# Layer norms from a covariance or on ScalarE, signals per tile, and zero products in TensorE's waits

### What is the reference?

```python
x = x + _layernorm(_L0_attn_ref(_layernorm(x), ...))   # a: linear attention, 16 heads, 32 exponential features
x = x + _layernorm(_L0_ffn_ref(_layernorm(x), ...))    # b: sigmoid(xr @ W_r.T) * (square(relu(xk @ W_k.T)) @ W_v.T)
x = x + _layernorm(_L1_attn_ref(_layernorm(x), ...))   # c: h_t = lam_t * h_(t-1) + Bu_t; y = h @ Wc.T + u * Dp
x = x + _layernorm(_L1_ffn_ref(_layernorm(x), ...))    # x: 8 experts of 176 channels, best 2, and one shared of 352
```

### What was edited?

For block 0 (`MOMENTS`) the inner norms of b, c and the router no longer look at the sum `xres + y * r`: variance and mean of the sum are put together from those of the two parts and their covariance, which VectorE takes with one operation per tile while the root of the output norm is under way. For blocks 1 to 3 (`ON_ACT`) the inputs of b and the router keep the mean of the norm before (the outputs added have mean zero), and ScalarE sums the squares; c keeps `bn_stats`. `ln_stats`, `ln_in` and `ln_add` signal each tile singly, and their readers wait per tile. Eleven pairs of products of zeros (`keep_clock_pe`) are put into TensorE's list, three near the start, one ahead of the first keys, seven between the heads and stage c. Banks and the order of the calls on all engines are set anew; the expert products are the same.

```diff
+        MOMENTS, ON_ACT = (0,), (1, 2, 3)
+        cov, known, need = (sb(n, [P, 3, NT]) for n in ("cov", "known", "need"))
+        in_b.mean = lambda i: (in_a if i // TC in MOMENTS + ON_ACT else in_b).mv[:, i, 0:1]
+        in_r.mean = lambda i: (in_c if i // TC in MOMENTS + ON_ACT else in_r).mv[:, i, 0:1]
...
+        def keep_clock_pe(pe, i):
+            k = BANK["hot", i]
+            take_free(pe, k)
+            for _ in range(2):
+                pe.matmul(banks[k][:, :], zeros[:, 0:P], zeros[:, :], start=True, stop=True)
...
-        def ln_stats(dve, ln, n, tiles, src):
+        def ln_stats(dve, ln, n, tiles, src, ready=None):
             for i in tiles:
-                ins = dve.bn_stats(ln.st[:, i, :], src(i))
-            ins.then_inc(ln.seen, 1)
-            dve.wait_ge(ln.seen, n + 1)
+                if ready is not None:
+                    after(dve, ready, i + 1)
+                dve.bn_stats(ln.st[:, i, :], src(i)).then_inc(ln.seen, 1)
             for i in tiles:
+                dve.wait_ge(ln.seen, i + 1 - TC * elsewhere(ln, n))
                 ins = dve.bn_aggr(ln.mv[:, i, :], ln.st[:, i, :])
             ins.then_inc(ln.agg, 1)
...
+        def ln_cov(dve, st, before, out, tiles, y, eps):
+            n = MOMENTS.index(tiles[0] // TC)
+            s = slice(tiles[0], tiles[-1] + 1)
+            after(dve, out.agg, tiles[0] // TC + 1)
+            for i in tiles:
+                ins = dve.scalar_tensor_tensor(out=xn[:, i, :], in0=xres[:, i, :], scalar=before.mean(i), in1=y(i),
+                                               op0=ALU.subtract, op1=ALU.mult, accum_out=cov[:, st, i:i + 1])
+            ins.then_inc(s_cov[st], 1)
+            old = need[:, st - 1, s] if st else before.mv[:, s, 1]
+            dve.tensor_scalar(known[:, st, s], old, 1.0 if st else 1.0 + eps, None, ALU.add)
+            dve.wait_ge(s_cov[st], 3 * n + 1)
+            dve.tensor_scalar(cov[:, st, s], cov[:, st, s], 2.0 / D, None, ALU.mult).then_inc(s_cov[st], 1)
+
+        def ln_need(dve, st, out, tiles, eps):
+            n = MOMENTS.index(tiles[0] // TC)
+            s = slice(tiles[0], tiles[-1] + 1)
+            dve.wait_ge(out.root, tiles[0] // TC + 1)
+            dve.wait_ge(s_cov[st], 3 * n + 2)
+            dve.scalar_tensor_tensor(out=cov[:, st, s], in0=out.r[:, s], scalar=-eps, in1=cov[:, st, s],
+                                     op0=ALU.mult, op1=ALU.add).then_inc(s_cov[st], 1)
+            dve.wait_ge(s_cov[st], 3 * n + 3)
+            for i in tiles:
+                ins = dve.scalar_tensor_tensor(out=need[:, st, i:i + 1], in0=cov[:, st, i:i + 1], scalar=out.r[:, i:i + 1],
+                                               in1=known[:, st, i:i + 1], op0=ALU.mult, op1=ALU.add)
+            ins.then_inc(s_need[st], 1)
+
+        def ln_power(pool, st, ln, tiles):
+            s = slice(tiles[0], tiles[-1] + 1)
+            pool.wait_ge(s_need[st], MOMENTS.index(tiles[0] // TC) + 1)
+            pool.tensor_tensor(ln.r[:, s], need[:, st, s], mhalf[:, s], ALU.pow).then_inc(ln.root, 1)
...
+        def ln_variance(act, ln, w, ready, tiles):
+            act.wait_ge(s_negm[w], ON_ACT.index(tiles[0] // TC) + 1)
+            for i in tiles:
+                act.wait_ge(ready, i + 1)
+                ins = act.activation(yb[:, i, :], xres[:, i, :], ACT.Square, bias=negm[:, w, i:i + 1], scale=D ** -0.5,
+                                     accum_out=ln.mv[:, i, 1:2])
+            ins.then_inc(ln.agg, 1)
...
         @block.tensor
...
             a_heads_pe(pe, 0)
+            keep_clock_pe(pe, 9)
+            keep_clock_pe(pe, 7)
             a_heads_pe(pe, 1)
             a_out_pe(pe, 0)
             a_queries_pe(pe, 1)
+            keep_clock_pe(pe, 8)
             a_out_pe(pe, 1)
+            keep_clock_pe(pe, 4)
             a_heads_pe(pe, 2)
             b_transpose_pe(pe, 0)
             b_key_pe(pe, 0)
             b_gate_pe(pe, 0)
             b_value_pe(pe, 0)
+            keep_clock_pe(pe, 10)
+            a_heads_pe(pe, 3)
             a_out_pe(pe, 2)
-            a_heads_pe(pe, 3)
             b_transpose_pe(pe, 1)
             b_key_pe(pe, 1)
             a_out_pe(pe, 3)
             b_gate_pe(pe, 1)
             b_value_pe(pe, 1)
+            keep_clock_pe(pe, 6)
+            keep_clock_pe(pe, 5)
             c_transpose_pe(pe, 0)
```

More of the change, by code:

```diff
@@ L214, in __init__ @@
                 self.done = sem(n + "_done")
+                self.mean = lambda i: self.mv[:, i, 0:1]
         in_a, in_b, in_c, in_r = (Norm(n) for n in ("in_a", "in_b", "in_c", "in_r"))
         out_a, out_b, out_c, out_x = (Norm(n) for n in ("out_a", "out_b", "out_c", "out_x"))
+        MOMENTS, ON_ACT = (0,), (1, 2, 3)
+        cov, known, need = (sb(n, [P, 3, NT]) for n in ("cov", "known", "need"))
+        negm = sb("negm", [P, 2, NT])
+        c_mean = sem("c_mean")
+        s_cov, s_need, s_negm = ([sem(f"{n}{i}") for i in range(3)] for n in ("s_cov", "s_need", "s_negm"))
+        in_b.mean = lambda i: (in_a if i // TC in MOMENTS + ON_ACT else in_b).mv[:, i, 0:1]
+        in_r.mean = lambda i: (in_c if i // TC in MOMENTS + ON_ACT else in_r).mv[:, i, 0:1]
         a_t, a_xt = sem("a_t"), sem("a_xt")
@@ L257, in take, with take_free @@
             emptied[k] = ((reader, n),)
+        def take_free(pe, k):
+            for s, m in emptied.get(k, ()):
+                after(pe, s, m)
+        def keep_clock_pe(pe, i):
[3 more added lines that the diff above has]
+                pe.matmul(banks[k][:, :], zeros[:, 0:P], zeros[:, :], start=True, stop=True)
         def block_a(t, a):
@@ L272, in tiles_c, with skipped, elsewhere @@
             return range(c * TC, (c + 1) * TC)
-        def ln_stats(dve, ln, n, tiles, src):
+        def skipped(n):
+            return len([c for c in MOMENTS if c < n])
+        def elsewhere(ln, n):
+            if ln not in (in_b, in_c, in_r):
+                return 0
+            return len([c for c in MOMENTS + (ON_ACT if ln is not in_c else ()) if c < n])
+        def ln_stats(dve, ln, n, tiles, src, ready=None):
             for i in tiles:
-                ins = dve.bn_stats(ln.st[:, i, :], src(i))
-            ins.then_inc(ln.seen, 1)
-            dve.wait_ge(ln.seen, n + 1)
+                if ready is not None:
+                    after(dve, ready, i + 1)
+                dve.bn_stats(ln.st[:, i, :], src(i)).then_inc(ln.seen, 1)
             for i in tiles:
+                dve.wait_ge(ln.seen, i + 1 - TC * elsewhere(ln, n))
                 ins = dve.bn_aggr(ln.mv[:, i, :], ln.st[:, i, :])
@@ L418, in a_root_pool @@
             ln_root(pool, in_a, c, tiles_c(c))
+            if c in ON_ACT:
+                ln_minus_mean(pool, 0, in_a, tiles_c(c))
         def a_in_dve(dve, c):
@@ L600, in a_out_pe @@
             after(pe, a_o, c + 1)
-            take(pe, k, out_a.done, c + 1)
+            take(pe, k, out_a.done, (c + 1) * TC)
             for q, i in enumerate(tiles_c(c)):
@@ L747, in c_skip_pe @@
             after(pe, c_xt, c + 1)
-            take(pe, k, out_c.done, c + 1)
+            take(pe, k, out_c.done, (c + 1) * TC)
             for q, i in enumerate(tiles_c(c)):
@@ L957, in x_transpose_pe @@
             after(pe, x_y, b + 1)
-            take(pe, k, out_x.done, x_blocks_c(b))
+            take(pe, k, out_x.done, x_blocks_c(b) * TC)
             for q in range(XBLOCKS[b][1]):
@@ L989, in x_add_dve, with b_cov_dve, b_need_dve, b_power_pool @@
             ln_add(dve, out_x, c, tiles_c(c), lambda i: x_tile(b, i))
+        def b_cov_dve(dve, c):
+            ln_cov(dve, 0, in_a, out_a, tiles_c(c), lambda i: tile(banks[BANK["ya", c]], i % TC), LN_EPS)
+        def b_need_dve(dve, c):
+            ln_need(dve, 0, out_a, tiles_c(c), LN_EPS)
+        def b_power_pool(pool, c):
+            ln_power(pool, 0, in_b, tiles_c(c))
+        def c_cov_dve(dve, c):
+            dve.wait_ge(b_y, c + 1)
+            after(dve, b_t, c + 1)
+            ln_cov(dve, 1, in_b, out_b, tiles_c(c), lambda i: yb[:, i, :], 4 * LN_EPS)
+        def c_need_dve(dve, c):
+            s = slice(c * TC, (c + 1) * TC)
+            ln_need(dve, 1, out_b, tiles_c(c), 4 * LN_EPS)
+            for i in tiles_c(c):
+                ins = dve.scalar_tensor_tensor(out=in_c.mv[:, i, 0:1], in0=out_b.mv[:, i, 0:1], scalar=out_b.r[:, i:i + 1],
+                                               in1=in_b.mean(i), op0=ALU.mult, op1=ALU.add)
+            ins.then_inc(c_mean, 1)
+        def c_power_pool(pool, c):
+            ln_power(pool, 1, in_c, tiles_c(c))
+            if c in ON_ACT:
+                ln_minus_mean(pool, 1, in_c, tiles_c(c))
+        def r_cov_dve(dve, c):
+            after(dve, c_t, c + 1)
+            ln_cov(dve, 2, in_c, out_c, tiles_c(c), lambda i: tile(banks[BANK["yc", c]], i % TC), LN_EPS)
+        def r_need_dve(dve, c):
+            ln_need(dve, 2, out_c, tiles_c(c), LN_EPS)
+        def r_power_pool(pool, c):
+            ln_power(pool, 2, in_r, tiles_c(c))
+        def b_variance_act(act, c):
```

(136 more changed lines are left out.)

259 lines of the change are left out of this document (120 added, 139 removed), and 29 rows, old and new, of the table BANK.

### What does the profiler show before the change?

The page is one execution under the profiler, slowest core; times in us unless marked ns, Lnnn a source line. Parts: engine busy times, 40 slices in busy tenths (PEclk is TensorE's granted clock), DMA queues, the critical chain, the costliest instruction groups (busy, mean ns, idle before and its releaser), DMA issues.

```text
span 146.0 us, 2689 instructions; the slowest of 8 cores (142.9 to 146.0 us)
## 1 busy us (share of the span) xinstructions
PE 128.4 (88%) x938; PEld 94.5 (65%) x938; DVE 92.1 (63%) x317; ACT 59.5 (41%) x169; POOL 81.8 (56%) x120
## 2 busy tenths in 40 slices
PE   6978589996669876789999999999999999999950
PEld 2354188644228654579999988887777576699940
DVE  2655780059865799787999949985477314743601
ACT  4033239970622343528464531454632124336220
POOL 0540000382792358972758897920499949497911
PEclk9999999999965999999999999999999999999996
DMA  5899991000000000000000000000000000010201
GB/s 90 219 175 318 347 314 44 4 0 7 0 2 0 0 2 4 0 0 0 2 4 0 0 0 0 0 4 2 0 0 0 0 0 4 0 38 0 72 0 36
DMA packets 2717, 6.17 MB, mean 42 GB/s; under 512 B 272, under 2 KB 1296, under 8 KB 2704
## 3 DMA queue, kind: packets, MB, share of 16 engines
q1 hardware_dynamic: 2704, 6.01, 14.6%
HBM read 5.49 MB, written 0.52 MB: 41 GB/s over the span
## 4 chain that ended last, share of the span: by engine, by line
PE 67%; DVE 11%; DMA 7%; POOL 3%; SPq 3%; ACT 3%; issue 2%; POOLq 1%; DVEq 0%; ACTq 0%
PE bank L946 17%; PE bank L907 9%; PE bank L910 9%; PE bank L908 9%; DMA mats_sb<-mats 7%; PE bank L500 3%; PE bank L560 3%; DVE den L591 2%; DVE xres L314 2%; PE bank L322 2%; PE bank L521 2%; PE bank L960 1%; ACT qphi L567 1%; PE bank L583 1%; PE bank L525 1%
## 5 line engine op out<-in xcount | busy, mean ns | idle before, releaser
L924 DVE TENSOR_TENSOR kphi<-bank,wg_st 128x256 f32<-128x256 f32 (+3 forms) x42 | 21.1, 508 | 18.8 <-PE bank L910 10.4
L933 POOL TENSOR_TENSOR kphi<-kphi,wu_st 128x256 f32<-128x256 f32 (+1 forms) x33 | 29.5, 918 | 3.8 <-ACT wu_st L873 2.3
L916 ACT ACTIVATE wg_st<-bank 128x256 f32<-128x256 f32 (+3 forms) x42 | 19.1, 455 | 29.1 <-PE bank L910 28.3
L946 PE MATMUL bank<-kphi,wd_sb 128*128 128x256 f32 (+3 forms) x84 | 29.2, 450 | 0.0
L907 PE MATMUL bank<-xh,wg_lo 128*128 128x256 f32 (+3 forms) x42 | 18.1, 430 | 0.0
L907 PE MATMUL bank<-xh,wu_lo 128*128 128x256 f32 (+3 forms) x42 | 17.0, 404 | 0.0
L946 PEld LDWEIGHTS bank<-kphi,wd_sb 128*128 128x128 f32 (+1 forms) x84 | 14.3, 190 | 3.1 <-issue 1.4
L409 POOL TENSOR_TENSOR wg_lo<-wg_st,wg_hi 128x440 fp32r<-128x440 f32 x4 | 4.4, 1131 | 17.0 <-ACT wg_hi L403 17.0
L827 POOL TENSOR_TENSOR ew<-euler,ew 128x16 f32<-128x16 f32 x4 | 11.6, 2901 | 3.8 <-DVE ew L820 3.8
L910 PE MATMUL bank<-xl,wg_hi 128*128 128x256 f32 (+3 forms) x42 | 13.5, 321 | 0.0
L908 PE MATMUL bank<-xh,wu_hi 128*128 128x256 f32 (+3 forms) x42 | 13.4, 319 | 0.0
(11 more groups left out here) (162 smaller groups left out, 276.4 us busy)
## 6 DMA issues: line engine op xcount, KB each, us to landing
cos_sin<-rope SPq DMA_DIRECT2D x2, 512.0 KB, 9.7
wd_sb<-wd SPq DMA_DIRECT2D x1, 896.0 KB, 14.4
wg_st<-wg SPq DMA_DIRECT2D x1, 880.0 KB, 11.8
wu_st<-wu SPq DMA_DIRECT2D x1, 880.0 KB, 13.0
xres<-x SPq DMA_DIRECT2D x4, 128.0 KB, 3.8
out<-xres SPq DMA_DIRECT2D x4, 128.0 KB, 1.7
wqkv_sb<-wqkv SPq DMA_DIRECT2D x1, 320.0 KB, 5.0
mats_sb<-mats SPq DMA_DIRECT2D x1, 320.0 KB, 10.2
```

The lines of the kernel that those rows point to most:

```text
L916: act.activation(sil[0:m, n % SIL_RING, 0:x_wide(b)], banks[hidden_bank(b, k, 0)][0:m, 0:x_wide(b)], ACT.Silu).then_inc(x_sil, 1)
L924: dve.tensor_tensor(gc[0:m, n % GU_RING, 0:x_wide(b)], banks[hidden_bank(b, k, 1)][0:m, 0:x_wide(b)], sil[0:m, n % SIL_RING, 0:x_wide(b)], ...
L933: pool.tensor_tensor(z, z, cw[:, x_cols(b)], ALU.mult).then_inc(x_gc, 1)
L946: pe.matmul(banks[Y_BANK][:, 0:x_wide(b)], wd_sb[0:m, j, :], gc[0:m, n % GU_RING, 0:x_wide(b)], start=(k == 0), stop=(k == NJ - 1)).then_i ...
```

### What were the times without the change?

| what | value |
|---|---|
| median of three runs | 146.81 us (146.42 to 147.85) |
| the profiled execution | 147.81 us; span of its slowest core 146.0 us (others from 142.9 us) |
| TensorE matmul | 128.4 us (88%), 938 instructions |
| VectorE | 92.1 us (63%), 317 instructions |
| ScalarE | 59.5 us (41%), 169 instructions |
| GpSimd | 81.8 us (56%), 120 instructions |
| chain that ended last | TensorE 67%, VectorE 11%, DMA 7%, GpSimd 3%, ScalarE 3% |
| L290, a square with its sum on ScalarE | 277 ns, and 198 ns for the read of the sum |
| mean granted clock of TensorE by core | 0.955 to 0.979 |

### What was expected?

The prediction took the chain up to the first expert product, then the nearly unbroken TensorE expert stretch, to set the end. Terms: 2.4 + 1.0 + 0.6 + 0.3 - 0.8 = 3.5 us gained, giving 143.3 us, range 140.0 to 146.9.

### Faster or slower?

Faster: a run takes 3.6% less time than it did.

The kernel after takes 142.23 us (median, lowest 142.06, highest 144.81, where one core has a span of 143.0 us), the kernel before beside it 147.33 us: ratio 0.964, 95% interval 0.959 to 0.969. In the profiled execution the spans of the eight cores lie between 139.5 and 140.3 us, before between 142.9 and 146.0 us; the median core gains 4.5 us (144.35 to 139.85). When the unchanged kernel after was measured again, nearly all its cores were at a granted clock of 0.81 from about 14 us to the end, and it took 158.8 us; what follows compares cores that were at the upper level of 2.4 GHz.

The account below looks back on a forecast made before the run.

Parts of the forecast that it names:

- The change pays by what it brings the first expert product forward: Start of the expert stretch, 66.53 us before: the gain equals how much earlier that product starts; what follows keeps its length.
- The zero products hold the clock and give back 2.4 us: TensorE, 39 to 48 us: zero products in the waits keep the clock at its full level; 2.4 us come back.
- VectorE's stretch 1.0 us: Chain from 48 to 58 us: input statistics of blocks 2 and 3 go to ScalarE, half paid back by covariance; 1.0 us.
- The router's chain 0.6 us: Ahead of the first expert product: router statistics and epsilon leave the chain, some 0.5 us of short operations enter; 0.6 us.
- signals per tile 0.3 us: Signalling each tile singly starts a transpose about 0.3 us earlier.
- Less 0.8 us for overruns, the zeros at 0.44 us each: Zero products overrunning their waits and more ScalarE work give back 0.8 us; 0.44 us each was used for the slower case.
- The change only reorders the expert products: From the first expert product at 66.53 us to the end: only reordered, so that stretch and the 5 us behind keep their length.
- the slower kernel that overruns would have made: Clock falls anyway, eleven zero pairs (9.7 us) overrun their waits by a third: about 148.1 us; slower by over 1%: 0.10.

### Why the forecast held in direction and range, and where its sum was off

The measured outcome, 5.1 us less (147.33 to 142.23 us) and 4.5 us on the median core (spans of 144.35 and 139.85 us), has one main cause: the new norms and the new order of the instructions (with its banks) together bring the first expert product forward by 4.0 us, of which 1.9 us come from a clock that no longer falls. Without a single zero product they keep 3.75 of the 4.5 us (20 core spans at the upper clock level, median 140.6 us). Neither pays alone: with the new norms and the zeros in the old order the kernel took 147.29 us, ratio 0.998; with the old norms and the zeros in the new order the cores at the upper level had a median of 144.8 us.

On the median core the 4.5 us are 0.75 us up to the first keys product, 0.4 us from there to the first transpose of b, 1.9 us from there to the first product of c, 0.95 us from there to the first expert product, and 0.5 us behind it. The 1.9 us are the held clock: the stretch takes 11.8 us in the kernel after; in the kernel before it took 11.9 and 11.8 us on the two cores whose clock stayed at 1.00 (2.4 GHz), and 13.5 to 13.9 us on the six whose clock fell.

- *The forecast was 143.3 us in a range of 140.0 to 146.9, faster by over 1% at 0.74.* The time is in the range. The sum was 3.5 us of gain against 5.1. That it came this near is in part luck: one term that shows no gain and two gains that the sum did not have offset each other, as the next points say.
- *The change pays by what it brings the first expert product forward.* Right: that product moved from 64.5 to 60.5 us on the median core, 4.0 of the 4.5 us; the stretch behind it became half a microsecond shorter.
- *The zero products hold the clock and give back 2.4 us.* The size was about right: the held clock is worth 1.9 us, and zero products put alone into the kernel before brought 2.0 us (145.70 us, ratio 0.985). The step failed in calling the zeros what holds it: in the new order the clock stays at 1.00 from 39 to 48 us without them, on all four cores at the upper level that were profiled so. What holds it there was not isolated. ScalarE's squares no longer stand between two exponentials that the heads wait for (0.52 us), and TensorE works 2.43 us of the three from 39 to 42 us, where it was 1.26 on the slowest core before; but other cores of the old order kept the clock with 1.44 us and, in one case, with 1.26, so this share alone does not decide it. In the new order the zeros are worth 0.75 us with all pairs out and 1.15 us with the seven pairs between the heads and stage c out, by the medians of the cores at the upper level. Without them the clock fell between 51 and 57 us on two of those four cores; in the kernel after it fell there on none of eight.
- *VectorE's stretch 1.0 us.* This term shows no gain: with the clock held the stretch from b to c took 11.8 to 11.9 us before and 11.8 after. The covariance of block 0 even costs there: with block 0 back on bn_stats it took 11.4 us.
- *The router's chain 0.6 us, signals per tile 0.3 us.* From the first product of c to the first expert product the kernel gains 0.95 us (10.05 to 9.1), and with block 0 back on bn_stats it is 10.05 us again: that gain is the covariance's. The price of the signals per tile was not measured by itself.
- *Less 0.8 us for overruns, the zeros at 0.44 us each.* The zeros take 0.26 us each in the middle of the kernel (four in 1.04 us). The spacing at the start of the kernel, 0.44 us, was the wrong measure; the profile shows a granted clock of 1.00 there too, and why they are slower there no run tells. Their overrun shows in the old order only: with the zeros alone and the clock held the stretch from b to c took 12.1 us, against 11.8 to 11.9 without zeros. In the new order it took 11.8 us with and without them, so the slower kernel that overruns would have made did not come.
- *The change only reorders the expert products.* They are only reordered, but the order ahead of them was taken as neutral as well, and it isn't. The forecast has no gain ahead of b, where 1.15 us lie: in six profiles with the new order of the first 16 us the first keys product comes at 15.9 to 16.8 us (medians of the cores), in five with the old order at 17.0 to 18.05. And the same norms took 147.29 us in the old order, where one small operation of the router's covariance on VectorE lasted 1.01 us beside a weight split on GpSimd, against 0.17 us in the new.
- *How much the order of the first 16 us is worth by itself stays open.* With the order up to the keys put back and the rest as after, the kernel took 146.20 us (ratio 0.996), nearly the whole gain lost; but 0.45 us of that lie ahead of b, and behind it GpSimd's mixing of the weights, moved along, held up two normalisations on VectorE (2.38 instead of 0.60 us), and the clock fell on four cores.
- *What the forecast didn't have.* The change can end slower in another way: the granted clock went to 0.81 at about 14 us and stayed there on nearly all cores when the same kernel was measured again: 158.8 us. With the old order of the first 16 us and the rest as after, this happened in one of ten executions, on a chip on which the new order itself was not run. What in the stretch does it, and what part the chip has in it, wasn't separated.

### What carries over to other kernels?

Cost a new way of computing together with the places of its calls: take the list of each neighbouring engine at that point, and look for a long operation that runs beside the short ones on the chain. Before you fill waits with idle products to hold the clock, look at the clock of every core and not of the slowest alone, and at what the wait is for; a shorter wait may do as well. Where the order at the start of a kernel was changed, measure the gain again, on other chips and with the granted clock of every core beside it.

### What did the runs show of the hardware that was not expected?

- A third level of the granted clock, 0.81, between 2.4 and 1.2 GHz. It sets in between 12 and 15 us and lasts to the end, with dips to 0.50 on top; spans of the kernel after go from about 140 us to 155 to 158 us. It takes neighbouring cores in pairs (0 and 1, 2 and 3, 4 and 5, 6 and 7): in the run with block 0 on bn_stats only cores 4 and 5 had it. The Trainium skill, "TensorE: Matmul & The Clock Gate", section "Seeing it yourself", describes a peak-current limiter that takes a die to 13/16 of the clock when three of its cores run dense matmuls. The level agrees (0.81); the grouping does not, since pairs had it while the other cores of their die ran the same kernel at the upper level, and the measurement decides. In the first measurement of the kernel after no core of its four executions had it.
- VectorE stands still beside GpSimd: an operation of 0.17 us on 128x2 elements with two inputs in SBUF lasted 1.00 to 1.02 us beside a GpSimd split of 1.12 us, on all eight cores, and two normalisations took 2.38 instead of 0.60 us beside two GpSimd products and a fill of `hs` (0.95 us). The Trainium skill, "SBUF — State Buffer", section "Who interferes with whom", says that a VectorE instruction with two SBUF inputs contends with a GpSimd instruction that reads SBUF; the small operation and the split agree, as both read two tensors in SBUF. The Trainium skill also says there that VectorE in a mode that uses two ports and GpSimd lock each other out of a shared port pair for a whole instruction; in which mode the normalisations ran, no row shows.
